# Moving the hi/lo split of the expert weights from GpSimd to ScalarE and VectorE

**Trace summary.** One profiled execution on the slowest core, in us unless ns is written; L12 is line 12 of the kernel. 1 busy time (PEld: TensorE's weight loads), 2 busy tenths in 40 slices (PEclk: granted clock), 3 DMA queues, 4 the chain that ended last, 5 costly groups with the idle time before them and its releaser, 6 DMA issues.

```text
span 917.6 us, 12030 instructions
## 1 busy us (share of the span) xinstructions
PE 766.2 (84%) x3764; PEld 591.4 (64%) x3764; DVE 637.4 (69%) x1092; ACT 391.0 (43%) x785; POOL 423.6 (46%) x420
## 2 busy tenths in 40 slices
PE   3605646599989999899989888988899989998998
PEld 2503323477776777677766776766677767776786
DVE  3896934567885679667796766666766776677645
ACT  1203313466655666567655555432222222222222
POOL 3065004455784559555793565343433443344330
PEclk9857758799999999999999999989999999999999
DMA  7312000000000000000001000123332333323321
GB/s 259 135 46 91 1 11 12 1 1 1 1 1 12 0 0 0 0 11 0 0 0 35 1 1 1 35 60 106 109 109 91 91 109 109 93 90 109 109 68 47
DMA packets 25885, 44.90 MB, mean 49 GB/s; under 512 B 3776, under 2 KB 10496, under 8 KB 25600
## 3 DMA queue, kind: packets, MB, share of 16 engines
q1 hardware_dynamic: 24320, 43.98, 15.1%
q10 hardware_dynamic: 1536, 0.56, 0.2%
HBM read 43.35 MB, written 1.18 MB: 49 GB/s over the span
## 4 chain that ended last, share of the span: by engine, by line
PE 54%; DVE 30%; ACT 6%; issue 5%; DMA 2%; SPq 1%; POOL 1%; DVEq 0%; ACTq 0%
PE ps L761 11%; PE ps L763 11%; PE ps L762 11%; DVE aT_lo L1292 4%; PE ps L975 3%; DVE hT L1551 3%; PE ps L913 3%; PE ps L987 3%; PE ps L1045 3%; PE ps L914 3%; PE ps L915 3%; DVE nmx L1382 3%; DVE paT_lo L1292 2%; PE ps L1021 2%; DVE aT L1325 1%
## 5 line engine op out<-in xcount | busy, mean ns | idle before, releaser
L530 POOL TENSOR_TENSOR W_hi<-kst,numbers 128x768 fp32r<-128x768 f32 x34 | 51.0, 1501 | 169.6 <-PE ps L915 169.6
L506 POOL TENSOR_TENSOR pa<-pa,rin 128x384 f32<-128x384 f32 (+1 forms) x64 | 62.4, 975 | 129.7 <-DVE rin L1400 129.7
L1292 DVE TENSOR_TENSOR aT_lo<-aT,aT_hi 128x512 fp32r<-128x512 f32 x68 | 87.4, 1285 | 47.3 <-ACT aT_hi L722 47.2
L722 ACT ACTIVATE aT_hi<-aT 128x512 fp32r<-128x512 f32 x68 | 43.0, 632 | 160.3 <-DVE aT L1325 160.3
L763 PE MATMUL ps<-lnT_hi,W_lo 128*128 128x512 f32 x272 | 108.4, 399 | 0.0
L761 PE MATMUL ps<-lnT_hi,W_hi 128*128 128x512 f32 x272 | 108.3, 398 | 0.0
L762 PE MATMUL ps<-lnT_lo,W_hi 128*128 128x512 f32 x272 | 108.1, 398 | 0.0
L617 ACT ACTIVATE pa<-ps,nbq,qsc 128x384 f32<-128x384 f32 (+1 forms) x128 | 91.8, 728 | 8.9 <-DVE nbq L1389 8.9
L1551 DVE TENSOR_TENSOR hT<-hT,cb 128x512 f32<-128x512 f32 x64 | 63.8, 996 | 43.8 <-ACT hT L716 43.0
L611 ACT ACTIVATE paT_hi<-ps 128x512 fp32r<-128x512 f32 x112 | 62.6, 597 | 69.0 <-PE ps L1045 68.8
L1292 DVE TENSOR_TENSOR paT_lo<-ps,paT_hi 128x512 fp32r<-128x512 f32 x112 | 73.5, 682 | 19.8 <-ACT paT_hi L611 19.6
(11 more groups left out here) (237 smaller groups left out, 1926.8 us busy)
## 6 DMA issues: line engine op xcount, KB each, us to landing
cb<-c_rows SPq DMA_DIRECT2D x64, 256.0 KB, 3.4
kst<-in_experts SPq DMA_DIRECT2D x34, 384.0 KB, 4.0
stag<-in_wq SPq DMA_DIRECT2D x2, 1024.0 KB, 8.4
stag<-in_wo SPq DMA_DIRECT2D x2, 1024.0 KB, 5.5
X<-in_x SPq DMA_DIRECT2D x4, 256.0 KB, 4.8
ctxT<-in_ctxT_in SPq DMA_DIRECT2D x1, 1024.0 KB, 12.7
ctx_sb<-in_ctx_in SPq DMA_DIRECT2D x1, 1024.0 KB, 15.6
ctB<-in_ctxT_in SPq DMA_DIRECT2D x4, 256.0 KB, 2.6
```

Source lines behind the costliest of these rows:

```text
L506: nc.gpsimd.tensor_tensor(pa[:, s, i, 0:n], pa[:, s, i, 0:n], rin[:, s, i:i + 1].to_broadcast([P, n]), ALU.mult).then_inc(pn_done, 1)
L1292: return nc.vector.tensor_tensor(parts[1], src, parts[0].bitcast(F32), ALU.subtract)
```

**Old kernel.**

| what | value |
|---|---|
| time, median of 3 runs | 915.38 us (914.0 to 916.62) |
| the profiled execution's own time, its span | 919.41 us, 917.6 us |
| busy share of PE / DVE / ACT / POOL | 84% / 69% / 43% / 46% |
| mean granted TensorE clock | 0.939 |
| POOL high part L530, 34 times | 1501 ns each |
| POOL low part L531, 34 times | 2019 ns each |
| ACT aT_hi L722, 128x512 | 632 ns each |
| DVE aT_lo L1292, 128x512, 68 times | 1285 ns each |

**Task.**

```python
w, idx = _gate(xf, gate_w)                       # top 6 of 32 experts
c = zeros((T, E)).at[arange(T)[:, None], idx].add(w)
g = einsum('td,eid->tei', xf, w11)
u = einsum('td,eid->tei', xf, w33)
y = einsum('tei,te,edi->td', silu(g) * u, c, w22)
shared = silu(xf @ sw1.T) * (xf @ sw3.T) @ sw2.T
x = x + tanh(g_ffn[1]) * (y + shared)
```

**Modification.** The first four experts are split by GpSimd as before. From the fifth on ScalarE writes the high part by a copy to fp32r, behind the activation's high part of the first and third half of the pair before, and VectorE the low part behind the low part of the activation of the same halves. ScalarE waits for the load and for `y_done`; VectorE waits for ScalarE by the new semaphore `wx_hi`. `w_split` is counted by VectorE. The loops of both engines are unrolled by two pairs, as TensorE's was. The loads and TensorE's program are as before.

```diff
--- before.py
+++ after.py
@@ -277,6 +277,7 @@
         kve_ready = sem("kve_ready")
         kc_normed = sem("kc_normed")
         w_hi = sem("w_hi")
+        wx_hi = sem("wx_hi")
         gate_done = sem("gate_done")
         gate_exp = sem("gate_exp")
         gate_turned = sem("gate_turned")
@@ -511,9 +512,9 @@
                     if old and not new:
                         if j == 5:
                             pool.wait_ge(q_done, UB * B)
-                            split_expert(0, 0, 0, False)
+                            split_expert(0, 0, 0)
                         elif j == 6:
-                            split_expert(0, 1, 1, False)
+                            split_expert(0, 1, 1)
                         elif j == 7:
                             norm_power(6, 7, 5)
 
@@ -521,12 +522,10 @@
                 pool.wait_ge(var_ready, n)
                 nc.gpsimd.tensor_tensor(rstd[:, lo:hi], ve[:, lo:hi], minus_half[:, lo:hi], ALU.pow).then_inc(rstd_ready, 1)
 
-            def split_expert(i, e, r, again=True):
+            def split_expert(i, e, r):
                 x = 2 * i + e
                 parts = ring[r]
                 pool.wait_ge(s_exp[e], 16 * (i + 1))
-                if again:
-                    pool.wait_ge(y_done, 4 * i - 5 + e)
                 link(nc.gpsimd.tensor_tensor(parts[0][:, 0, :], W[:, e, :], numbers[:, 0:1].to_broadcast([P, EW]), ALU.mult), w_hi, x + 1)
                 nc.gpsimd.tensor_tensor(parts[1][:, 0, :], W[:, e, :], parts[0][:, 0, :].bitcast(F32), ALU.subtract).then_inc(w_split, 1)
 
@@ -537,13 +536,8 @@
             norm_power(7, 8, 6)
 
             pool.wait_ge(o1_done, UB * B)
-            split_expert(1, 0, 2, False)
-            split_expert(1, 1, 3, False)
-            with pool.Fori(1, N // 2) as q:
-                for r in range(4):
-                    split_expert(2 * q + r // 2, r % 2, r)
-            split_expert(N - 1, 0, 0)
-            split_expert(N - 1, 1, 1)
+            split_expert(1, 0, 2)
+            split_expert(1, 1, 3)
 
 
         @block.scalar
@@ -738,10 +732,22 @@
             for n in (2, 3):
                 silu(n, n % 2)
                 high(n, n % 2, False)
-            with act.Fori(1, N - 1) as i:
+            def expert_hi(i, e, r):
+                act.wait_ge(s_exp[e], 16 * (i + 1))
+                act.wait_ge(y_done, 4 * i - 5 + e)
+                nc.scalar.activation(ring[r][0][:, 0, :], W[:, e, :], ACT.Copy).then_inc(wx_hi, 1)
+
+            def pair_of_experts(i, r):
                 for v in range(4):
                     silu(4 * i + v, v % 2)
                     high(4 * i + v, v % 2, False)
+                    if v % 2 == 0:
+                        expert_hi(i + 1, v // 2, (r + 2 + v // 2) % 4)
+
+            pair_of_experts(1, 2)
+            with act.Fori(1, N // 2) as q:
+                pair_of_experts(2 * q, 0)
+                pair_of_experts(2 * q + 1, 2)
             for v in range(4):
                 silu(4 * (N - 1) + v, v % 2)
                 high(4 * (N - 1) + v, v % 2, False)
@@ -1544,6 +1550,12 @@
                 attention(b, range(UB), True, True)
             attention(B - 1, range(UB), True, False)
 
+            def expert_rest(i, e, r):
+                x = 2 * i + e
+                v.wait_ge(w_split, x)
+                v.wait_ge(wx_hi, x - 3)
+                rest(cut(ring[r], every, 0, every), W[:, e, :]).then_inc(w_split, 1)
+
             def half(i, w):
                 n, s, e, a = 4 * i + w, w % 2, w % 2, w // 2
                 v.wait_ge(silu_done, n + 1)
@@ -1577,9 +1589,16 @@
             multiply(3, 1)
             act_rest(3, 1)
             choose_experts(4, 8)
-            with v.Fori(1, N - 1) as i:
+            def pair_of_experts(i, r):
                 for w in range(4):
                     half(i, w)
+                    if w % 2 == 0:
+                        expert_rest(i + 1, w // 2, (r + 2 + w // 2) % 4)
+
+            pair_of_experts(1, 2)
+            with v.Fori(1, N // 2) as q:
+                pair_of_experts(2 * q, 0)
+                pair_of_experts(2 * q + 1, 2)
             for w in range(4):
                 half(N - 1, w)
                 if w == 2:
```

**Outcome.** The edit saved 2.7% of the run time.

The changed kernel takes 891.46 us (median of 5 runs, 888.71 to 892.72), the kernel before 915.64 us in the same comparison; the ratio is 0.9725 with a 95% interval of 0.9703 to 0.9748. With all the runs of the kernel before that were made in this study its median is 915.35 us (13 runs), so the gain is 915.35 - 891.46 = 23.9 us. The profiled execution of the changed kernel took 888.71 us (span 886.9).

The account below looks back on a forecast made before the run. From about 640 us on TensorE was taken as the bound, one expert pair every 18.3 us. 915.4 - 19.8 (waits for aT_lo) - 2.5 (opening) gave about 893 us, with 888.5 to 900 in 8 of 10 cases.

Parts of the forecast that it names:

- GpSimd makes the wait: Expert stage from about 640 us: GpSimd's splits stretch VectorE's aT_lo from 0.69 to 1.96 and 2.35 us, making TensorE wait.
- Two splits back to back push aT_lo past the moment TensorE wants it, one alone does not: Each expert pair: two consecutive GpSimd splits make aT_lo late, 1.29 us idle; otherwise it is ready about 1.8 us early.
- 13 waits of TensorE of about 1.5 us, 19.8 us in all: TensorE's waits for aT_lo from about 640 us on: all 13 should go, 13 x 1.5 = 19.8 us saved.
- The new work fits into idle time of ScalarE and VectorE: Once per two halves of 4.19 us: ScalarE's copy, about 0.95 us, and VectorE's subtraction, about 1.04, fit idle time.
- Some 3 us from the opening's chain of gate operations, of which 2.5 us reach the end: Opening of the expert stage: without the fifth and sixth experts' GpSimd splits, VectorE's chain shortens, saving perhaps 2.5 us overall.
- In-order engines might be held by a late expert load, 923 us: Late loads or hand-over delay silu and gate product, 1 us for each of 30 splits: about 923 us; slower 0.03.

**Why the prediction was right, and where a size was off.**

The prediction was 893 us with a range of 888.5 to 900; measured were 891.46 us. The main cause of the 23.9 us is contention between GpSimd and VectorE over SBUF: while GpSimd reads and writes there, VectorE's operations with two SBUF inputs are held, and twice in a row this reached TensorE. When GpSimd was made to do the same operations again beside the changed kernel, on other data and with nobody waiting for them, the time went back to 916.14 us.

- "GpSimd makes the wait": right. While GpSimd reads SBUF, VectorE's operations with two SBUF inputs take 1.96 to 2.35 us in place of 0.69 and end 0.54 or 0.55 us after GpSimd's. With GpSimd busy as long but only writing they kept 0.69 us, with no wait of TensorE after 640 us. A rival, that weights or load buffers come earlier, is ruled out by the 916.14 us.
- "Two splits back to back push aT_lo past the moment TensorE wants it, one alone does not": right. With the kernel before and only the second split put two halves later, VectorE was held more often, four times a pair where it was three, and the time was still only 893.8 us. TensorE asks for aT_lo some 1.8 us after it is ready, and that slack takes one split but not two.
- "13 waits of TensorE of about 1.5 us, 19.8 us in all": right in its value. A pair went from 18.27 to 16.74 us, 13 x 1.53 = 19.9 us; with the fifth and sixth expert kept on GpSimd and all later ones moved, the gain was 915.35 - 895.11 = 20.2 us (by the 95% interval of the ratio 17.6 to 21.4). The working behind the 1.5 was not sound: to 1.29 us idle it added that the next matmul "lasts 0.50 us in place of 0.23", but 0.50 is a recorded duration, 0.40 in the other rows there, and 0.23 is the distance of two starts. By the starts at 754.62, 756.31 and 756.65 the stop cost (1.69 - 0.23) + (0.34 - 0.23) = 1.57 us, nearly the same by luck.
- "The new work fits into idle time of ScalarE and VectorE": right, with durations slightly too long. Scaled by elements, the copy on ScalarE was put at 0.95 us and the subtraction on VectorE at 1.04; they take 0.83 and 0.96 us, so a part of each operation's time does not grow with its elements (half as many again took 0.27 us more on VectorE, 0.69 to 0.96). VectorE is left 0.24 us ahead of its next product, ScalarE 0.60. The section on the trn2 errata of the Trainium skill's page "VectorE: DVE Perf Modes" has (N + 151)/0.96 ns for a float32 tensor_tensor addition, which for 768 elements is an estimate of 957 ns; the trace's 0.96 us for the subtraction agrees.
- "Some 3 us from the opening's chain of gate operations, of which 2.5 us reach the end": the mechanism was right, and this term came out small. It measured 3.7 us (895.11 against 891.46, four and five runs of up to 4 us spread, so that the times alone do not tell 3.7 from 2.5); TensorE's wait there fell by 3.75 us, from 4.30 to 0.55. The three held operations cost 3.6 us in the trace of before (1.59 - 0.69, 1.82 - 0.17 and 1.18 - 0.17 us), more than the 3 us put down for them, and all of it was on the chain, where the sum lost half a us on the way. TensorE's clock was left out of the sum. In the kernel before, behind the wait of 4.30 us, its granted clock was 0.61 of full from 628 to 632 us, between its two levels of 1.2 and 2.4 GHz; eight matmuls there came 0.43 us apart in place of 0.23. In the changed kernel, behind 0.55 us, the clock stays at 1.00. The four other traces have waits of 3.3 to 4.3 us there, and each shows a lower clock behind it (0.50 to 0.77 in the lowest stretch of 4 us).
- "In-order engines might be held by a late expert load, 923 us": this did not happen. At the first expert that ScalarE and VectorE split, ScalarE's copy starts at 616.76, before the recorded end of aT_hi (616.85), and its load had landed by 604.67. None of the 30 copies is preceded by a wait, and from 640 us on TensorE has no wait in the trace.

The two profiled executions differ by 30.7 us in span, more than the 23.9 us of the medians. Some of this is ahead of the change: the first silu of the expert stage starts at 592.24 before and at 589.50 after, 2.7 us apart in identical work, and in the trace of before the granted clock was 0.55 from 600 to 604 us where the other has 1.00. The kernel in which GpSimd only writes is the changed kernel up to this point, and its trace has a dip there too (0.50 from 600 to 604 us). So the dip comes with some executions, whether the change is in or not.

**What to carry to other kernels.**

Where VectorE and GpSimd work at the same time, compare the durations of one VectorE operation in the timeline: a group's mean of 1285 ns hid two kinds, 0.69 us and about 2 us, and the long ones end some 0.54 us after a GpSimd instruction. Then ask whether that lateness meets an engine's deadline; here one delay was absorbed and two in a row cost 1.5 us a pair, so that spacing GpSimd's work was worth 21.6 us and moving it to idle slots of ScalarE and VectorE 23.9 us. Look at small tensor_scalar operations in a dependent chain too: there 0.17 us became 1.82 us behind a split, and 3.55 us behind memsets.

**What the runs showed of the hardware that was not expected.**

- Between GpSimd's memsets a tensor_scalar may or may not get its turn. One over 128x4, recorded 0.08 us before a series of five and 0.05 us after the tiny product ahead of it, ended 0.03 us after the last of them (3.55 us). One over 128x32, recorded 0.90 us into another such series, ended 0.03 us after the second of five (0.55 us). No run shows what makes the difference. VectorE's two-input operations got their turn between GpSimd's product and its subtraction.
- The holding goes both ways. In the kernel before, from 638 to 866 us, GpSimd's subtraction takes 2.17 to 2.19 us where VectorE's held aT_lo runs on into it, and 1.83 to 1.86 us where it does not.
- Some hundredths of a us decide which engine is held: aT_lo 0.02 us ahead of GpSimd's product took 0.69 us and GpSimd 2.00 us, 0.06 us behind it 1.96 and 1.47 us. Closer than that the recorded starts do not tell the order: of two aT_lo recorded 0.01 us ahead of a product, one took 2.02 us (603.17 against 603.18, kernel before) and one 0.69 us, with 2.01 us for GpSimd (859.66 against 859.67, second split put two halves later). The last pair that GpSimd splits in the kernel before, in which aT_lo came first, had no wait of TensorE.
- The run in which GpSimd worked for nobody had 14 waits between 640 us and the end, not 13, but the last is of another kind: 0.68 us at 882.13, after VectorE's new subtraction had been held for once (2.48 us in place of 0.96).
- Pure writes of GpSimd, 136 memsets and 93.8 us of them between 640 and 880 us, left VectorE's two-input operations at 692 and 693 ns.
